# Scan stage: the low part of delta times x is formed on TensorE during the turn, not by a GpSimd subtraction

## The edit

GpSimd's subtraction (`low_term`) is gone, and `hl` holds the high part alone. For each block of 64 tokens TensorE did one bf16 transpose of both parts; now it does three products into one fp32 PSUM block: the high part by the unit matrix (upper half), the high part by minus the unit matrix (lower half), and the fp32 product delta x by an fp32 unit matrix added to that lower half. A PSUM bank now holds four blocks and not eight, so a full unit has 14 blocks in four groups and four evictions where there were two. The turning moves from steps 12 and 14 to steps 8 to 14, two blocks in each. The output product is cut into eight pairs, at steps 11 to 15 and 0 to 2 of the next unit. ScalarE's preparation of the next unit comes one step earlier, as does GpSimd's product; VectorE's add of the residual moves from step 0 to step 4.

```diff
-        hl = sb("s_hl", [128, NB, 2, 64], BF16)
+        hl = sb("s_hl", [128, NB, 64], BF16)
...
+                def turn_block(pe, o, b):
+                    pe.matmul(o[0:64, :], hl[:, b, :], eye_sb[:], start=True, stop=True)
+                    pe.matmul(o[64:128, :], hl[:, b, :], minus[:], start=True, stop=False)
+                    return pe.matmul(o[64:128, :], dxt[:, b * 64:(b + 1) * 64], eyef[:], start=False, stop=True)
...
                 def first_turned(pe):
-                    pe.wait_ge(s_dx0.sem, 2)
-                    for h in range(2):
-                        t0, nt = part(0, h)
-                        for b in range(2 * nt):
-                            mi = pe.transpose(ps_u[1][:, h * CH:(h + 1) * CH].bitcast(BF16)[:, b * 128:(b + 1) * 128],
-                                              hl[:, 2 * t0 + b, :, :].rearrange("p r t -> p (r t)"), eye_sb[:])
-                        mi.then_inc(s_T.up())
-
-                def turned(pe, w, h):
-                    if h == 0:
+                    pe.wait_ge(s_dx0.sem, 3)
+                    pe.wait_ge(s_hi.sem, 1)
+                    for b in range(width(0) // 64):
+                        mi = turn_block(pe, ps_u[b // 8][:, b % 8 * 128:(b % 8 + 1) * 128], b)
+                        if b in (7, width(0) // 64 - 1):
+                            mi.then_inc(s_T.up())
+
+                def turned(pe, w, i, j):
+                    nb = width(w) // 64
+                    if i >= turned_in(w):
+                        return
+                    if j == 0 and i == 0:
                         pe.wait_ge(s_ex.sem, ex_before(w) + 2)
-                    else:
-                        pe.wait_ge(s_Te.sem, 2 * w + 1)
-                    pe.wait_ge(s_dx.sem, dx_before(w + 1))
-                    t0, nt = part(w, h)
-                    for b in range(2 * nt):
-                        mi = pe.transpose(ps_t[:, b * 128:(b + 1) * 128],
-                                          hl[:, 2 * t0 + b, :, :].rearrange("p r t -> p (r t)"), eye_sb[:])
-                    mi.then_inc(s_T.up())
+                        pe.wait_ge(s_hi.sem, w + 1)
+                    elif j == 0:
+                        pe.wait_ge(s_Te.sem, turned_before(w) + i)
+                    b0, b1 = 4 * i, min(4 * i + 4, nb)
+                    for b in range(b0 + 2 * j, min(b0 + 2 * j + 2, b1)):
+                        mi = turn_block(pe, ps_z[:, (b - b0) * 128:(b - b0 + 1) * 128], b)
+                        if b == b1 - 1:
+                            mi.then_inc(s_T.up())
 
...
-                        if w + 1 < U and n in (1, 4):
-                            low_delta(pe, w + 1, n // 4)
-                        if w + 1 < U and n in (12, 14):
-                            turned(pe, w + 1, n // 14)
+                        if w + 1 < U and n in (1, 3):
+                            low_delta(pe, w + 1, n // 3)
+                        if w - 1 in piece_at and n < 3:
+                            output(pe, piece_at[w - 1], 10 + 2 * n, 12 + 2 * n)
                         if n == 5 and w > 0:
                             open_y(pe, w)
                         if n in (6, 7, 9, 10):
                             skip(pe, w, n // 9, 4 * (n % 3 == 1))
-                        if w in piece_at and n in (11, 13, 15):
-                            output(pe, piece_at[w], *{11: (0, 5), 13: (5, 11), 15: (11, ET)}[n])
+                        if w + 1 < U and 8 <= n < 15:
+                            turned(pe, w + 1, (n - 8) // 2, n % 2)
+                        if w in piece_at and n >= 11:
+                            output(pe, piece_at[w], 2 * n - 22, 2 * n - 20)
                         make_u(pe, w, n)
...
+                    n = 8 if w == 0 else 4
+                    b0, b1 = n * i, min(n * i + n, width(w) // 64)
+                    o = ps_z if w else ps_u[i]
+                    act.activation(out=dxT[w % 2][:, b0:b1, :].rearrange("p a b -> p (a b)"),
+                                   in_=o[:, 0:(b1 - b0) * 128], func=AF.Copy)._wait_ge(
+                                       s_T.sem, turned_before(w) + i + 1).then_inc(s_Te.up())
...
-                    if n == 1 and w > 0:
-                        evict(act, w, 1)
-                    if n == 5 and w + 1 < U:
+                    if n < 2 and w > 0:
+                        evict(act, w, 2 + n)
+                    if n == 4 and w + 1 < U:
                         grow(act, w + 1, 0)
                     if n == (6 if w else 2):
                         seed(act, w)
-                    if n == 8 and w + 1 < U:
+                    if n == 7 and w + 1 < U:
                         grow(act, w + 1, 1)
                         delta(act, w + 1)
                     if n == 9:
                         take_skip(act, w, 0)
-                    if n == 11 and w + 1 < U:
+                    if n == 10 and w + 1 < U:
                         high(act, w + 1)
+                    if n in (12, 14) and w + 1 < U:
+                        evict(act, w + 1, n // 2 - 6)
                     if n == 12:
                         take_skip(act, w, 1)
                     if n == 13:
                         silu(act, w)
-                    if n == 15 and w + 1 < U:
-                        evict(act, w + 1, 0)
...
-                    if n == 0 and w - 1 in piece_at:
-                        add_residual(v, piece_at[w - 1])
                     if n == 3 and w > 0:
                         gate(v, w - 1)
+                    if n == 4 and w - 1 in piece_at:
+                        add_residual(v, piece_at[w - 1])
...
-                def low_term(pool, w):
-                    nb = width(w) // 64
-                    pool.wait_ge(s_dx.sem, dx_before(w) + 1)
-                    pool.tensor_tensor(hl[:, 0:nb, 1, :],
-                                       dxt[:, 0:width(w)].rearrange("p (a t) -> p a t", t=64),
-                                       hl[:, 0:nb, 0, :], ALU.subtract)._wait_ge(
-                                           s_hi.sem, w + 1).then_inc(s_dx.up())
 
...
-                    if w + 1 < U and n == 5:
+                    if w + 1 < U and n == 4:
                         product(pool, w + 1)
-                    if w + 1 < U and n == 8:
-                        low_term(pool, w + 1)
```

More of the change, by code:

```diff
@@ L1399, in scan_own @@
         rp = [sb(f"s_rp{j}", [128, CH]) for j in range(2)]
+        eyef = sb("s_eyef", [128, 128])
+        minus = sb("s_minus", [128, 128], BF16)
         rows = oww[:].rearrange("p a d -> p (a d)")[:, 0:NS * 64 * late[2]].rearrange(
@@ L1404, in scan_own @@
         ps_z = ps("s_psz", [128, CH])
-        ps_t = ps_z[:].bitcast(BF16)
         ps_o = ps("s_pso", [128, CH])
@@ L1442, in scan_own @@
         ex_before = lambda w: 3 * w - 1 if w else 0
-        dx_before = lambda w: 2 * w - 2 if w else 0
+        turned_in = lambda w: 2 if w == 0 else -(-width(w) // 256)
+        turned_before = lambda w: sum(turned_in(v) for v in range(w))
         def channels(w):
@@ L1567, in low_delta @@
                     elif w > 1:
-                        pe.wait_ge(s_Te.sem, 2 * w)
+                        pe.wait_ge(s_Te.sem, turned_before(w))
                     t0, nt = part(w, h)
@@ L1603, in make_u @@
                     if n == 0:
-                        pe.wait_ge(s_Te.sem, 2 * (w + 1))
+                        pe.wait_ge(s_Te.sem, turned_before(w + 1))
                     if w % ET == 0:
@@ L1695, in grow @@
                         if w > 2:
-                            act.wait_ge(s_dx.sem, dx_before(w - 1) - 1)
+                            act.wait_ge(s_dx.sem, w - 2)
                         act.wait_ge(s_a.sem, NS * (w - 1))
@@ L1711, in first_grow @@
                         s_mn.sem, 1).then_inc(s_ex.up())
[L1713 to L1717, removed]
                 def delta(act, w):
@@ L1725, in high, with evict @@
                     if w > 0:
-                        act.wait_ge(s_T.sem, 2 * w)
-                    act.activation(out=hl[:, 0:width(w) // 64, 0, :],
+                        act.wait_ge(s_T.sem, turned_before(w))
+                    act.activation(out=hl[:, 0:width(w) // 64, :],
                                    in_=dxt[:, 0:width(w)].rearrange("p (a t) -> p a t", t=64),
                                    func=AF.Copy)._wait_ge((s_dx if w else s_dx0).sem,
-                                                          dx_before(w) + 1).then_inc(s_hi.up())
-                def evict(act, w, h):
-                    if w >= 2 and h == 0:
-                        act.wait_ge(s_u.sem, NS * (w - 1))
[L1735 to L1738, removed]
+                                                         w if w else 3).then_inc(s_hi.up())
+                def evict(act, w, i):
+                    if i >= turned_in(w):
+                        return
+                    if w >= 2 and i == 0:
+                        act.wait_ge(s_u.sem, NS * (w - 1))
+                    n = 8 if w == 0 else 4
```

(18 more changed lines are left out.)

## What the kernel has to compute

```python
xn = _layernorm(x, axis=-1)
x = x + _L0_attn_ref(xn, ...) + _L0_ffn_ref(xn, ...)
# in _L0_attn_ref: D_MODEL 1024, D_INNER 2048 (E), D_STATE 16; here 4 x 4096 tokens
x = _rmsnorm(resid, norm_w); skip = x @ skip_w.T; x = silu(conv(x @ in_w.T))
A = -jnp.exp(A_log)
delta = jax.nn.softplus(x @ wd1.T @ wd2.T + wd2_b)
Bm = x @ wb.T; Cm = x @ wc.T
def step(h, inp):
    xt, dt, bt, ct = inp
    A_bar = jnp.exp(dt[..., None] * A)
    h = A_bar * h + (dt * xt)[..., None] * bt[:, None, :]
    y = jnp.einsum('ben,bn->be', h, ct)
    return (h, y)
y = (scan(step) + x * W_D) * silu(skip)
return resid + y @ out_w.T
```

## Where the time went without the edit

| | |
|---|---|
| median of 3 runs | 2894.39 us (2888.99 to 2944.22) |
| profiled execution | 2896.57 us; span of its slowest core, an even one, 2895.2 us |
| spans of the even cores 0, 2, 4, 6 | 2888.8, 2895.2, 2885.8, 2882.1 us |
| spans of the odd cores 1, 3, 5, 7 | 2881.6, 2876.3, 2878.0, 2879.4 us |
| granted TensorE clock, core 2 and core 1 | 0.910 and 0.844 |
| busy on core 2: VectorE, GpSimd, TensorE, ScalarE | 87%, 83%, 75%, 69% of the span |
| core 2 from 1750 to 2280 us (530 us, inside the scan): VectorE, GpSimd, TensorE, ScalarE busy | 514.3, 519.3, 410.0, 434.5 us |

### Its profile

One profiled execution on the slowest core, in us unless ns is written; L12 is line 12 of the kernel. 1 busy time (PEld: TensorE's weight loads), 2 busy tenths in 40 slices (PEclk: granted clock), 3 DMA queues, 4 the chain that ended last, 5 costly groups with the idle time before them and its releaser, 6 DMA issues. The chain is left out here.

```text
span 2895.2 us, 56647 instructions; the slowest of 8 cores (2876.3 to 2895.2 us)
## 1 busy us (share of the span) xinstructions
PE 2158.1 (75%) x19743; PEld 1157.7 (40%) x19743; DVE 2505.3 (87%) x1899; ACT 1996.6 (69%) x2867; POOL 2389.6 (83%) x1674
## 2 busy tenths in 40 slices
PE   1278888998898897567666766777777677777767
PEld 1234444554443343333333333444444344444433
DVE  7889987997555787699999999999999899999991
ACT  7867765665322454688888888888888777777760
POOL 6788876776544365899999999999999999999990
PEclk9999999999999998698899988888888888999988
DMA  6635556887354434821111143122111712211104
GB/s 228 207 137 184 193 162 185 288 273 251 130 172 149 174 122 154 193 86 28 28 28 28 41 109 99 57 57 57 57 57 57 158 54 66 73 57 57 57 29 157
DMA packets 204082, 339.88 MB, mean 117 GB/s; under 512 B 56675, under 2 KB 114454, under 8 KB 203798
## 3 DMA queue, kind: packets, MB, share of 16 engines
q1 hardware_dynamic: 203798, 336.17, 37.6%
HBM read 234.06 MB, written 102.07 MB: 116 GB/s over the span
## 5 line engine op out<-in xcount | busy, mean ns | idle before, releaser
L1831 DVE TENSOR_TENSOR_SCAN s_hb<-s_ab,h_sb,s_psu 128x896 f32<-128x896 f32 x768 | 1529.2, 2060 | 70.3 <-PE s_psu L1610 63.4
L1872 POOL TENSOR_TENSOR s_hcb<-s_hb,s_Crep 128x896 bf16<-128x896 f32 x768 | 1427.0, 1897 | 29.2 <-DVE s_hb L1831 18.6
L1793 ACT ACTIVATE s_ab<-s_dt,A_sb 128x896 f32<-128x896 f32 x768 | 785.7, 1032 | 51.4 <-DVE s_hb L1831 50.8
L1610 PE MATMUL s_psu<-s_Bd,s_dxT 128*128 128x64 bf16 x10752 | 485.6, 201 | 350.2 <-DVE s_hb L1831 328.3
L1610 PEld LDWEIGHTS s_psu<-s_Bd,s_dxT 128*128 128x128 bf16 x10752 | 424.3, 103 | 621.5 <-issue 597.6
L1620 PE MATMUL s_psy<-s_hcb,eye_sb 128*128 128x512 bf16 (+1 forms) x1536 | 467.8, 397 | 40.3 <-POOL s_hcb L1872 38.2
L446 POOL TENSOR_TENSOR w_x<-w_x,w_sml 128x1024 f32<-128x1024 f32 (+1 forms) x152 | 281.4, 1851 | 154.4 <-DVE w_sml L520 146.9
L490 DVE SCALAR_TENSOR_TENSOR w_x<-w_big,w_x 128x1024 f32<-128x1024 f32 (+1 forms) x304 | 348.4, 1146 | 21.1 <-ACT w_big L723 15.6
L439 POOL TENSOR_TENSOR w_q<-w_x,w_sml 128x1024 bf16<-128x1024 f32 (+1 forms) x152 | 281.3, 1851 | 50.3 <-DVE w_x L490 47.2
L555 PE MATMUL f_psg<-wall,f_xq 128*128 128x448 bf16 (+1 forms) x1008 | 227.2, 369 | 49.2 <-ACT f_h L678 49.2
L571 PE MATMUL f_psd<-wall,f_hqT 128*128 128x512 bf16 x924 | 222.8, 382 | 47.9 <-DVE f_r L506 47.9
(11 more groups left out here) (113 smaller groups left out, 2844.5 us busy)
## 6 DMA issues: line engine op xcount, KB each, us to landing
racc<-f_r SPq DMA_DIRECT2D x63, 512.0 KB, 5.6
w_xl<-x_own SPq DMA_DIRECT2D x42, 512.0 KB, 4.7
f_r<-racc SPq DMA_DIRECT2D x42, 512.0 KB, 6.3
sxc<-c_xc SPq DMA_DIRECT2D x48, 448.0 KB, 2.6
s_xct<-sxc SPq DMA_DIRECT2D x48, 448.0 KB, 4.7
f_xq<-sxq SPq DMA_DIRECT2D x63, 256.0 KB, 5.8
s_ymt<-sym SPq DMA_DIRECT2D x28, 512.0 KB, 5.8
s_skw<-sskw SPq DMA_DIRECT2D x48, 256.0 KB, 4.8
```

Source lines behind the costliest of these rows:

```text
L1610: mi = pe.matmul(ps_u[k % 2][:, tb * 64:(tb + 1) * 64], dxT[w % 2][:, tb, :], Bd[:, n, tb % 2, tb // 2, :], start=True, stop=True)
L1793: act.activation(out=ab[k % 4][:, 0:width(w)], in_=dtile[w % 2][:, 0:width(w)], func=AF.Exp, scale=A_sb[:, col:col + 1])._wait_ge(s_ex.sem ...
L1831: v.tensor_tensor_scan(hb[k % 4][:, 0:width(w)], ab[k % 4][:, 0:width(w)], ps_u[k % 2][:, 0:width(w)], h0_sb[:, col:col + 1], ALU.mult, AL ...
L1872: pool.tensor_tensor(hcb[k % 4][:, 0:wd], hb[k % 4][:, 0:wd], Crep[:, n, 0:wd], ALU.mult)._wait_ge(s_h.sem, k + 1).then_inc(s_hc.up())
```

## Timing with the edit

Slower: a run takes 10.0% more time than it did.

The changed kernel takes 3184.03 us (median of 6 runs; lowest 3173.76), the kernel before 2892.09 us: a ratio of 1.0996, 95% interval [1.0980, 1.1011], so about 10% slower. In the profiled execution the even cores now span 3165.6 to 3181.4 us, some 280 us more than before, and the odd cores 2976.7 to 2997.2 us, about 100 us more; even cores have 48 units of full width, odd cores 16 and then 16 narrow ones.

A forecast was written before the change was run, and what follows sets the result against it. The prediction took GpSimd to bound the scan by a little, VectorE next; GpSimd's gain, at most 55 us, was spent on TensorE's added work, a net loss of 10 us, giving 2904 us, range 2866 to 2960.

The forecast's parts named there:

- GpSimd sets the pace by a little: Own scan: GpSimd, nearly full, paces it through TensorE; removing 1.9 us a unit returns at most 55 us on even cores.
- A turned block costs 0.4 us: TensorE's turn: two products and an estimated four-pass fp32 one take some 0.4 us a block, about 5 us more a unit.
- PSUM's two buffers absorb 1.4 us: Scan steps 9 to 14: of the lengthening by TensorE's added work, PSUM's two buffers hide about 1.4 us.
- a net 0.2 us a unit: Whole unit: GpSimd's gain is spent on TensorE, leaving a net loss of about 0.2 us a unit.
- stalls of 1 to 2 us in 28 units: Units with output: what PSUM does not absorb stalls VectorE 1 to 2 us a unit, about its earlier idle time.
- the 10 us of loss: Whole kernel: the net loss of about 0.2 us a unit was put at 10 us in all.
- The remark that the turn at step 8 also waits for the high part: TensorE's turn at step 8: it waits for the high part, now made barely in time; no size given.
- The chance of slower by over 2%: Whole kernel: 0.18 for slower by over 2%, beside 0.79 for within 2% and 0.03 for faster by over 2%.
- The rival: Scan steps: TensorE's added products overload them; a theory of the follow-up experiments, given no chance in the prediction.

## Afterwards

### Why the prediction was wrong

The main cause: TensorE waits, in its fixed order, for ScalarE. The turn goes through one PSUM bank in four groups, and the eviction of one group stands in ScalarE's order behind the silu with two table loads, 4.6 us. TensorE waited 136.5 us for it in 40 units, and VectorE's scans with it: the gap ahead of the scan of step 12 averages 3.3 to 3.8 us a unit. In the kernel before the first eviction stood behind the silu too, but TensorE needed it only two steps after it had turned that half, and waited 18.8 us in 41 units; now it needs the bank one step after. A second wait, for the high part that ScalarE makes just before the turn, took TensorE another 73.2 us. With the second eviction ahead of the silu the time fell from some 3178 us to 3080 us; with the silu behind all evictions as well, to 2972 us; with the turn a step later, so that it no longer waits for the high part, to 2917 and 2922 us, while the kernel before takes about 2893 us. So some 260 of some 285 us came back by order alone, with every product kept. The points of the prediction, in its order:

- *GpSimd sets the pace by a little, so sparing it 1.9 us a unit returns up to 55 us.* Wrong: that GpSimd hardly waits was read as GpSimd setting the pace. Of VectorE's 46.8 us of idle time in the kernel before only 1.2 us ended with GpSimd, and 41.0 us with TensorE. In the kernel before with the subtraction cut to one block of 14, the time was 2892.3 us, the same as before. GpSimd's idle time ahead of its products rose from 15.2 to 71.1 us in 1380 us, and VectorE's stayed (46.8 and 47.9 us). VectorE's own idle time sits for the most part ahead of the scan of step 6 (0.61 us in one unit of the kernel before), where it waits for TensorE. GpSimd, busy 98% of a stretch inside the scan, followed VectorE, busy 97%.
- *A turned block costs 0.4 us, 5 us more a unit.* Too high, not too low: a pair took 0.67 us, so 0.33 us a block, and 14 x (0.33 - 0.08) = 3.5 us a unit. One fp32 product cost 0.22 us against 0.06 us for a bf16 one (a pair without fp32, four products, took 0.23 us), 3.7 times as much. The Trainium skill, "FP8 and Floating Point Precision", section "TensorE Precision Notes", says that true fp32 goes through the array four times. The trace is near that.
- *PSUM's two buffers absorb 1.4 us, and only the overlong steps of units with output stall VectorE, a net 0.2 us a unit.* This step failed, and with it the time. It added up TensorE's work by step as if the bank were always free and ScalarE always ready: TensorE's wait for the evictions, 3.4 us a unit, was put at nothing. The stalls are largest in units without output (7.4 us in the gaps of one, where the kernel before had 0.9; 5.1 to 6.7 us in three units with output). They are waits and not a full TensorE: in the 200 us from 1400 us on it is busy 138.40 us, against 138.26 us before. (Those 200 us hold fewer units, so a unit does take more of it, by this some 28 us against 23; part of that is the lower clock told below, and with the waits nearly gone it is 26 us.) Nor do the prediction's terms give its loss: stalls of 1 to 2 us in 28 units are 28 to 56 us, against a return of at most 55 us, so the 10 us of loss has no term of its own.

The remark that the turn at step 8 also waits for the high part, made "barely in time", had the mechanism and not the size: TensorE waited 73.2 us in 40 units, 1.8 us each, and VectorE 1.4 us in a unit. The chance of slower by over 2%, 0.18, was far too small: the diff cut two evictions into four, at ScalarE's steps 12, 14, 0 and 1 around the silu of step 13, and apart from that remark the sum left ScalarE's order out.

The rival, that the added products themselves overload TensorE, holds in part: leaving out the fp32 products alone gave about 80 us. But this is what they cost while the waits stand. With the waits nearly gone and all products kept the kernel is within about 1% of the kernel before. Whether the silu's new place would help the kernel before as well was not tried. What that last 1% (about 25 us of the slowest core) is made of was not taken apart; it is some 15 us on even cores and some 30 us on odd cores, which have only 16 units of full width.

ScalarE's part can be read with the Trainium skill, "ScalarE: Activation LUTs", section "What ACT_TABLE_LOAD costs", which gives a load of 1283 ns and about 1380 ns of drain for each switch to another set. The trace agrees with the load (1283 ns mean). It does not show the drain: the exp before the silu ended at 1406.14 and the silu began at 1407.45, 1.31 us later, and that is what holds here.

### What to carry to other kernels

When work moves onto an engine that takes its input or gives its output through a shared buffer, write down for each handoff at which place of the other engine's order it is released, and what long operations (a table switch above all) stand ahead of it. Cutting a buffer's turn into more groups adds such handoffs, and each must clear the long block on its own. And before a relief is counted as a gain, look for an idle gap of the pace-setter that ends with the relieved engine: a high busy share alone does not show one.

### What the runs showed that was not expected

- A wait moves: with the second eviction put right, TensorE's 3.8 us wait came back as 3.7 us for the third group, so the first repair gave 98 us and not the 182 us of the gap.
- The wait costs clock too. Ahead of the 3.76 us wait, from 1400 to 1407.5 us, the granted clock was 1.00, and behind it, from 1411.4 to 1416.5 us, 0.50: the two levels, 2.4 and 1.2 GHz. There TensorE's 14 products took 0.93 us (0.58 ahead of it) and a pair of blocks 1412.69 - 1411.47 = 1.22 us (0.67). So, as an estimate from these rows, 0.9 us of the 3.79 us gap ahead of scan 12 is the lower clock. From 1400 to 1600 us the granted clock was 0.83 in the changed kernel, 0.91 in the kernel before, and 0.90 in the one with the turn a step later and the waits nearly gone, where TensorE was busy longer (152.50 us).
